# Attention probabilities transposed in groups of eight tiles, with one copy out of PSUM for each group

**Profile.** One profiled execution on the slowest core, in us unless ns is written; L12 is line 12 of the kernel. 1 busy time (PEld: TensorE's weight loads), 2 busy tenths in 40 slices (PEclk: granted clock), 3 DMA queues, 4 the chain that ended last, 5 costly groups with the idle time before them and its releaser, 6 DMA issues.

```text
span 6672.7 us, 67295 instructions; the slowest of 8 cores (6583.7 to 6672.7 us)
## 1 busy us (share of the span) xinstructions
PE 3675.4 (55%) x14240; PEld 1457.6 (22%) x14240; DVE 2092.9 (31%) x5093; ACT 1333.6 (20%) x4508; POOL 760.4 (11%) x1444
## 2 busy tenths in 40 slices
PE   5657666565423445555665665666888522376411
PEld 2222222222101112222222222222333201132100
DVE  1120011212356555554444443441000132211233
ACT  0000100000013334444444444441000011100000
POOL 2323333232100000000000000001221000111000
PEclk8888888888655555555555555556777655576655
DMA  8878787787300000000000000004677433363333
GB/s 123 130 105 129 111 127 114 114 129 105 60 7 1 7 7 1 7 1 7 1 1 7 1 1 7 1 1 98 155 162 161 124 95 113 111 134 72 78 114 107
DMA packets 408751, 471.76 MB, mean 71 GB/s; under 512 B 168064, under 2 KB 284800, under 8 KB 404032
## 3 DMA queue, kind: packets, MB, share of 16 engines
q0 software_dynamic: 207360, 252.27, 25.7%
q1 hardware_dynamic: 201024, 215.19, 10.6%
HBM read 652.41 MB, written 67.11 MB: 108 GB/s over the span
## 4 chain that ended last, share of the span: by engine, by line
PE 31%; DVE 25%; DMA 17%; issue 12%; ACT 10%; DVEq 2%; SPq 1%; POOL 1%; ACTq 0%; POOLq 0%; PEldq 0%
PE pw L484 8%; DMA wqt<-wqT 5%; ACT Ebuf L427 4%; PE pso L320 4%; DVE Cm L374 4%; PE pq L235 4%; PE pk L160 3%; DMA wkvt<-wkT 3%; PE psS L416 3%; DMA wkvt<-wvT 3%; ACT Ebuf L434 3%; PE pB L751 2%; DVE SBc L365 2%; DVE Cm L376 2%; PE pH L717 2%
## 5 line engine op out<-in xcount | busy, mean ns | idle before, releaser
L308 PE MATMUL ptr<-identb,Pn 128*128 128x128 bf16 x2304 | 587.9, 265 | 763.6 <-DVE Pn L445 514.9
L312 ACT COPY PT<-ptr 128x128 bf16<-128x128 bf16 x2304 | 576.5, 266 | 752.5 <-PE ptr L308 722.1
L484 PE MATMUL pw<-oft,wot 128*128 128x512 bf16 x2048 | 551.6, 443 | 138.2 <-DMA oft<-oscr 135.7
L160 PE MATMUL pk<-xbt,wkvt 128*128 128x512 bf16 x2048 | 519.4, 406 | 191.0 <-DMA wkvt<-wkT 80.4
L235 PE MATMUL pq<-xot,wqt 128*128 128x512 bf16 x2048 | 503.6, 395 | 173.7 <-DMA wqt<-wqT 140.4
L475 POOL DMA_DIRECT2D wot<-woT x256 | 135.1, 528 | 3392.3 <-ACTq L97 2852.6
L308 PEld LDWEIGHTS ptr<-identb,Pn 128*128 128x128 bf16 x2304 | 241.2, 105 | 1193.4 <-issue 1092.9
L354 PE MATMUL psS<-Kfm,Qfm 128*128 128x512 bf16 (+1 forms) x640 | 327.2, 550 | 286.4 <-ACT Ebuf L427 280.4
L427 ACT ACTIVATE Ebuf<-psS,ngm 128x512 bf16<-128x512 f32 (+2 forms) x512 | 300.8, 587 | 309.8 <-PE psS L416 238.2
L434 ACT ACTIVATE Ebuf<-SBf,ngm 128x384 bf16<-128x384 f32 (+1 forms) x256 | 154.0, 601 | 994.2 <-DVE SBf L403 973.0
L320 PE MATMUL pso<-PT,Vtm 128*128 128x128 bf16 x2304 | 338.7, 265 | 15.8 <-ACT PT L312 12.7
(11 more groups left out here) (113 smaller groups left out, 3709.0 us busy)
## 6 DMA issues: line engine op xcount, KB each, us to landing
xot<-xoT POOLq DMA_DIRECT2D x256, 256.0 KB, 5.4
oft<-oscr SPq DMA_DIRECT2D x256, 256.0 KB, 3.9
xbt<-xbT POOLq DMA_DIRECT2D x256, 128.0 KB, 5.7
wkvt<-wkT POOLq DMA_DIRECT2D x128, 256.0 KB, 7.1
wkvt<-wvT POOLq DMA_DIRECT2D x128, 256.0 KB, 6.8
wqt<-wqT POOLq DMA_DIRECT2D x256, 128.0 KB, 6.4
wot<-woT POOLq DMA_DIRECT2D x256, 128.0 KB, 3.9
x1t<-x1Tscr SPq DMA_DIRECT2D x96, 256.0 KB, 3.7
```

The lines of the kernel that those rows point to most:

```text
L160: ins = te.matmul(pk[kb][:], wkvt[b][:, kb * 128:(kb + 1) * 128], xbt[b][:], start=(ch == 0), stop=(ch == 31))
L308: tv = p.inc(te.transpose(ptr[j][:], Pn[:, kt * 128:(kt + 1) * 128], identb[:]), "ST")
L312: ev[kt] = p.inc(sc.copy(PT[:, kt * 128:(kt + 1) * 128], ptr[j][:]), "SS")
L484: ins = te.matmul(pw[blk * 2 + hf][:], wot[b][:, blk * 128:(blk + 1) * 128], oft[b][:, hf * 512:(hf + 1) * 512], start=(ch == 0), stop=(ch ...
```

**Old kernel.**

| quantity | value |
|---|---|
| time, median of 2 runs | 6649.81 us (6644.32 to 6655.31) |
| time of the profiled execution | 6674.31 us |
| span of the profiled execution (core 5, the slowest) | 6672.7 us |
| busy PE / DVE / ACT | 3675.4 / 2092.9 / 1333.6 us |
| transposes of Pn (L308) | 2304, 265 ns each |
| copies out of ptr (L312) | 2304, 266 ns each |
| value matmuls (L320) | 2304, 265 ns each |
| attention with ntile = 16, about | 4040 to 4572 us of the span |
| granted TensorE clock, 2100 to 4500 us | 0.50 to 0.51 of full speed |

**Task.**

```python
scores = einsum('bhqd,bhkd->bhqk', q, k) / sqrt(128)      # q, k after rotary embedding
masked = where(causal, scores, NEG)
chunk_max = masked.reshape(b, 32, s, n_chunks, 16).max(-1)
_, topk_idx = top_k(chunk_max, 8)
tok_mask = repeat(any(topk_idx[..., None] == arange(n_chunks), -2), 16, -1)
allowed = causal & (tok_mask | init_mask | recent_mask)
attn = softmax(where(allowed, scores, NEG))
out = einsum('bhqk,bhkd->bhqd', attn, v) @ wo.T
x = layernorm(x + out)
x = layernorm(x + low_rank_ffn(x))
```

**Change tried.** Each of the two PSUM tiles ptr becomes 1024 columns wide. Up to eight tiles of Pn are transposed into one of them, with one semaphore increment after the last; one ScalarE copy of up to 1024 columns takes the group to PT. The value matmul of tile kt waits for the copy of its group. The number of transposes and of value matmuls and their order within each kind stay.

```diff
-            ptr = [sp.enter_context(nc.psum_tensor(f"ptr{j}", [128, 128], BF16)) for j in range(2)]
+            ptr = [sp.enter_context(nc.psum_tensor(f"ptr{j}", [128, 1024], BF16)) for j in range(2)]
...
+                ngr = (ntile + 7) // 8
                 ev = {}
-                for kt in range(ntile):
-                    j = kt % 2
+                for g in range(ngr):
+                    j = g % 2
+                    nt = min(8, ntile - g * 8)
                     p.w(te, "SV", sv_pn)
                     gs, gv = trg[j]
                     p.w(te, gs, gv)
-                    tv = p.inc(te.transpose(ptr[j][:], Pn[:, kt * 128:(kt + 1) * 128], identb[:]), "ST")
+                    for t in range(nt):
+                        kt = g * 8 + t
+                        ins = te.transpose(ptr[j][:, t * 128:(t + 1) * 128],
+                                           Pn[:, kt * 128:(kt + 1) * 128], identb[:])
+                    tv = p.inc(ins, "ST")
                     p.w(sc, "ST", tv)
-                    if kt == 0:
+                    if g == 0:
                         p.w(sc, "ST", t_av_prev)
-                    ev[kt] = p.inc(sc.copy(PT[:, kt * 128:(kt + 1) * 128], ptr[j][:]), "SS")
-                    trg[j] = ("SS", ev[kt])
+                    ev[g] = p.inc(sc.copy(PT[:, g * 1024: g * 1024 + nt * 128],
+                                          ptr[j][:, 0:nt * 128]), "SS")
+                    trg[j] = ("SS", ev[g])
                 t_pt_last = p.cnt["ST"]
                 for kt in range(ntile):
-                    p.w(te, "SS", ev[kt])
+                    p.w(te, "SS", ev[kt // 8])
```

**After the run.** The kernel now needs 3.6% less time.

The kernel after takes 6406.51 us (median of 11 runs, 6382.38 to 6463.67), the kernel before 6646.69 us in the same comparison (10 runs, 6625.26 to 6669.62). The ratio is 0.9636, with a 95% interval of 0.9607 to 0.9665: 240 us, or 3.6%, faster. The profiled execution of the kernel after has a span of 6398.3 us.

The account below looks back on a forecast made before the run. The prediction took the later of the transpose and VectorE branches to bound each head, with VectorE's the limit after the change. Gains of 8.1 us times 32 heads made 260 us: 6385 us, 8 times in 10 between 6340 and 6465 us.

Parts of the forecast that it names:

- The transpose branch shrinks to about 4.6 us with 16 tiles: Attention stage, 16 tiles: value matmuls start 2.4 us after the first transpose instead of 6.16 us, and end at 4.6 us.
- The cost was the stops, not the number of copies: Attention stage, transposes of Pn: the change takes away the handshake of each 128-column tile; no separate size given.
- VectorE's branch becomes the limit: Attention stage, 16 tiles: value matmuls end at 4.6 us, just before VectorE's mnegb at 4.9 us, so VectorE's branch limits.
- The blocks with 4 and 6 tiles neither gain nor lose: Attention blocks below 8 tiles: no gain, because VectorE already ends last there.
- The strongest way to the other side: Attention groups serialize transposes, 2 us copies and value matmuls; short blocks lose what long ones gain: about 6630 us, no separate chance.
- The sum, 260 us: Attention stage: gains per head over the block sizes sum to 8.1 us, times 32 heads 260 us.
- The terms of 3.2, 2.4, 1.6, 0.8 and 0.1 us a head: Attention blocks with 16, 14, 12, 10 and 8 tiles: gain per head, the gap less a 0.2 us handoff, partly interpolated.
- The terms with 14 and 12 tiles: Attention blocks with 14 and 12 tiles: gains of 2.4 and 1.6 us a head, interpolated between 16 and 10 tiles.

**Why the prediction was right.**

The main cause: before the change TensorE stopped every two tiles until ScalarE had emptied a PSUM tile, 0.77 us a pair, so that in the blocks with 10 tiles or more the transposes and value matmuls of a head ended after VectorE's mask. The timeline of the kernel before shows the round trip, with each engine idle for 0.27 us until the other releases it:

```profile
4301.16 0.50 PE L308 MATMUL ptr<-identb,Pn 128*128 128x128 bf16 x2 [0.27 <-ACT PT L312]
4301.52 0.50 ACT L312 COPY PT<-ptr 128x128 bf16<-128x128 bf16 x2 [0.27 <-PE ptr L308]
...
4301.93 0.50 PE L308 MATMUL ptr<-identb,Pn 128*128 128x128 bf16 x2 [0.27 <-ACT PT L312]
```

With 16 tiles the mask transpose started 8.32 us after the first transpose of the same cycle, though its input was there after 4.91 us. Grouping eight transposes takes the stops away: the mask transpose starts after 5.16 us, 0.24 us behind its input. The seven blocks that follow the first got 242.2 us shorter, and the kernel went from 6646.69 to 6406.51 us.

**The transpose branch shrinks to about 4.6 us with 16 tiles.** Right: the value matmuls were forecast to end 4.6 us after the first transpose and ended after 4.58 us. They were forecast to start after 2.4 us (eight transposes 1.1, one copy 1.0, handoffs 0.25 us) and did so after 2.42 us. Two small errors in it cancel in part, which is luck: eight transposes take 1.01 us, less than forecast, and the two handoffs, 0.15 us to ScalarE and 0.25 us back, are longer; the copy takes 1.01 us. Sixteen transposes take 1.86 us, where 0.137 us each was forecast; with the last one's 0.265 us taken off they start (1.86 - 0.265)/15 = 0.106 us apart, at a granted clock of 0.50, the lower level, 1.2 GHz. The Trainium skill, "TensorE: Matmul & The Clock Gate", section "Wait — 56ns, not 53.3ns?", gives 106.7 ns from start to start for 128 columns at that level, and the trace agrees.

**The cost was the stops, not the number of copies.** Right, and shown from both sides. With the groups of eight kept but each emptied by eight narrow copies, 2304 copies again, the kernel took 6389.16 us, a ratio of 0.956 to the kernel before where the change itself has 0.9636: nothing of the gain was lost. With the wide copies kept and only a stop after each tile put back, through an engine that is idle in this stage, it took 6546.95 us, ratio 0.9807, and the blocks gave back 106.2 of the 242.2 us. A stop without a copy in it is shorter than the old one (0.5 us against 0.77 us for two tiles), so it gives back a part and not the whole. All these kernels have room for sixteen tiles in PSUM in place of two; whether that room, with a signal for each tile and no stop, would do as well as the groups, no run shows.

**VectorE's branch becomes the limit.** Right. With its longest instruction cut from 1.89 to 0.27 us, the kernel after gained 94.4 us in these blocks (ratio 0.9493 in place of 0.9636), the kernel before 21.5 us, 15.9 us of it with 4 and 6 tiles. So before the change VectorE's branch decided only in the short blocks, and now it decides in all of them. With 8 tiles the two branches ended together before: the mask transpose started 0.25 us behind its input (median of that block), as it does after the change, and the block gained 1.5 us.

**The blocks with 4 and 6 tiles neither gain nor lose.** Right: 242.9 against 243.2 us and 269.7 against 269.5 us. The strongest way to the other side, groups that serialize transposes, copy and value matmuls at 2 us a copy and 0.24 us a transpose, did not come about: the wide copy took about 1 us, and in the block with 8 tiles, one single group, the value matmuls ended 3.60 us after the first transpose, ahead of VectorE's mask at 3.72 us (medians over the heads of core 5).

**The sum, 260 us, was 18 us too high.** (Taken from the 6649.81 us on record it gives 6390 us; the forecast said 6385 us.) The terms of 3.2, 2.4, 1.6, 0.8 and 0.1 us a head, for 16, 14, 12, 10 and 8 tiles, measured 96.1/32 = 3.00, 2.22, 1.53, 0.76 and 0.05 us. With 16 tiles the head that was read stood above the average: its cycle took 16.49 us before (from 4315.79 to 4332.28 us), where 31 cycles of that block averaged 16.38 us. After the change most cycles take 13.33 us, but some take 13.5 to 13.7 us, and the mean is 13.40 us. 16.38 - 13.40 = 2.98 us is what a cycle really gave. The single head was taken for the mean: its mask transpose started 3.41 us behind its input, where the median of the block's heads was 3.22 us. The terms with 14 and 12 tiles were interpolated from it and came out too high with it; the mechanism stood.

Whether the copy of a group could run along behind its transposes, rather than wait for the last of them, no run shows. The Trainium skill, "PSUM — Partial Sum Buffer", section "PSUM bank collisions raise a hardware error", says that two engines must not use the same bank on the same partitions at once, and that waits should guard whole banks. A group of 1024 bf16 columns is 2 KB on each partition, which by that page is one bank; no run here shows what a collision does.

**What to carry to other kernels.**

When two engines pass small tiles through two buffers, look at the round trip, not at their busy shares: here TensorE and ScalarE were each idle for 0.27 of the 0.77 us of a pair. Hand over in groups, with two groups in flight; here the width of the copy mattered much less than how seldom the producer stopped. The gain ends where the parallel branch takes over, so read when that branch's result is ready in every block size, and average the cycle over a block rather than take one head.

**What was not expected.**

TensorE's clock rose in one of the variants, the kernel with groups of eight transposes but eight narrow copies for each group (6389.16 us). There the value matmuls start right behind the transposes (the kernel after has a pause of 0.56 us there), and in the blocks with 14 and 16 tiles the granted clock left 0.50 for some cycles. Windows of core 5 of that kernel, one cycle each (busy time of PE, PEld, DVE, ACT, POOL, then granted clock, DMA share, GB/s):

```profile
3888.00:3901.00 13.00, 7.72 (x41) 4.11 (x41) 6.67 (x15) 6.70 (x28) 0.00 (x0) 0.63 0.00 1
3901.00:3914.00 13.00, 8.46 (x41) 4.25 (x41) 6.67 (x15) 6.26 (x27) 0.00 (x0) 0.50 0.01 1
```

Its timeline, a cycle with the higher clock from its transposes to its mask matmuls, and the mask matmuls of a cycle without:

```profile
3893.72 1.86 PE L312 MATMUL ptr<-identb,Pn 128*128 128x128 bf16 x16 [1.85 <-DVE Pn L454]
...
3895.40 2.66 PE L329 MATMUL pso<-PT,Vtm 128*128 128x128 bf16 x16
...
3899.61 0.86 PE L425 MATMUL psS<-e16gb,mnT 128*128 128x512 bf16 x4 [0.50 <-ACT mnT L421]
...
4190.64 1.55 PE L425 MATMUL psS<-e16gb,mnT 128*128 128x512 bf16 x4 [0.50 <-ACT mnT L421]
```

At the higher clock, part of the cycle at the level of 2.4 GHz, the four mask matmuls take 0.86 us in place of 1.55 us. They lie on the chain, and several cycles of that block take 12.60 us in place of 13.33 us. That is why the variant's blocks with 14 and 16 tiles are 6.6 and 6.1 us shorter than those of the kernel after (393.8 against 400.4 us, 434.4 against 440.5 us), although its copies take longer in all. In the kernel after, the granted clock is 0.50 from 2100 to 4300 us (core 6). What raised the clock is not shown: TensorE worked without a break from 3893.72 to 3898.06 us before that cycle's faster matmuls, but it worked as long without a break from 4184.71 to 4189.09 us, and the mask matmuls after that stayed at 1.55 us.

The other surprise is how cheap narrow copies are one behind the other. A copy of 128 columns lasts 0.266 us in the kernel before, where it runs between stops. In the kernel with groups of eight and narrow copies, one lasts longer, but sixteen in a row took 2.81 us, one every 0.176 us, so that they overlap. From its page:

```profile
L320 ACT COPY PT<-ptr 128x128 bf16<-128x128 bf16 x2304 | 415.7, 324 | 657.7 <-PE ptr L312 657.6
```
